# Transposing the exponentials and the attention output by DMA instead of on TensorE

## The edit

The exponentials and the output are split into halves in SBUF before they are transposed: ScalarE writes the high half (`e_high`, and the copy to `o_s[0]`), GpSimd the low half (`e_low`, and the subtraction to `o_s[1]`). Each half of the exponentials is then transposed by two DMA transfers of 256 KB (two head groups each), each half of the output by one of 128 KB, all issued by SyncE's queue in a fixed order. The split tiles lie in weight tiles that are no longer used. The transposes on TensorE, and the PSUM evictions after them, are gone.

The four stages stay, but the product with `v` now runs one period later, in stage f, between the k product and the second y product, and the projection at the end of that period; the scaling by the gate and the scatter follow in a further stage h (`late`, batch t-3), so that one more period stands at the end. The two y products are issued apart from each other, the high half of `y[0]` moves from VectorE to ScalarE, and the PSUM banks are dealt out anew.

```diff
e = sb("e", [P, GROUPS, KC, PICKED])
+        e_s = [w_split[1][p] for p in range(2)]
         e_t = pair("e_t", [P, GROUPS, KC, PICKED])
...
+        o_s = [w_split[0][p][:, TC, :] for p in range(2)]
         o_t = pair("o_t", [P, KC, PICKED])
...
-        ps_xqk = [S[0], S[1]]
-        ps_ot = S[2]
-        ps_z = B[3]
-        ps_picked = S[2][:, 0:2]
-        ps_proj = S[3]
-        ps_alpha = S[3]
+        ps_xt = [B[0], B[1]]
+        ps_xqk = [B[2], B[3]]
+        ps_y = [S[0], B[0]]
+        ps_z = S[1]
+        ps_sel = [S[3], B[0]]
+        ps_picked = B[1][:, 0:2]
+        ps_alpha = S[2]
+        ps_q, ps_k = S[0], S[1]
+        ps_o = [B[2], B[3]]
         ps_scores = S
-        ps_et = S
-        ps_sel = [B[2], B[3]]
-        ps_q, ps_k, ps_v = B[2], B[3], B[0]
-        ps_y = [B[1], B[2]]
-        ps_xt = [B[0], B[1]]
-        ps_msg = [B[1], B[2]]
-        ps_o = [B[3], B[0]]
+        ps_v = B[2]
+        ps_msg = [B[0], B[1]]
+        ps_proj = B[3]
...
+            period(BATCHES + 2, end + 1, 0, gnn=False, attn=False, tail=False, late=True, nxt=False)
...
+            def turn_e(p, b, n, ready):
+                sp.wait_ge(ready, b * GROUPS + 2 * n + 2)
+                sp.dma_start_transpose(e_t[p][:, 2 * n:2 * n + 2, :, :].rearrange("p i j q -> p (i j) q"),
+                                       e_s[p][:, 2 * n:2 * n + 2, :].rearrange("p i q -> p (i q)"))\
+                    .then_inc(e_t_loaded, 16)
+
+            def turn_o(p, b, ready):
+                sp.wait_ge(ready, b + 1)
+                sp.dma_start_transpose(o_t[p][:, :, :], o_s[p]).then_inc(o_t_loaded, 16)
+
+            def period(t, gnn, attn, tail, nxt):
+                if attn:
                     sp.wait_ge(x_mid_ready, (t - 1) * TC + TC)
-                    load_x(t + 1, slot(half, par, -1)[0])
-                if attn:
-                    sp.wait_ge(x_mid_ready, (t - 1) * TC + TC)
-                    buf = slot(half, par, 1)[0]
-                    sp.dma_start(out_view[t - 1], x_mid[buf][:, :, :]).then_inc(out_stored[buf], 16)
-                if gnn and not (isinstance(t, int) and t + 2 >= BATCHES):
+                    sp.dma_start(out_view[t - 1], x_mid[(t - 1) % 2][:, :, :]).then_inc(out_stored[(t - 1) % 2], 16)
+                    if nxt:
+                        load_x(t + 1, (t + 1) % 2)
+                if tail:
+                    turn_e(0, t - 2, 0, e_hi_ready)
+                    turn_e(0, t - 2, 1, e_hi_ready)
+                    turn_e(1, t - 2, 0, e_lo_ready)
+                    turn_e(1, t - 2, 1, e_lo_ready)
+                if gnn and t + 2 < BATCHES:
                     sp.wait_ge(al_masked_ready, t + 1)
-                    load_adj(t + 2, slot(half, par, -2)[0])
+                    load_adj(t + 2, t % 2)
                 if nxt:
-                    turn_x(0, t, slot(half, par, -1)[0], xn_hi_ready)
-                    turn_x(1, t, slot(half, par, -1)[0], xn_lo_ready)
+                    turn_x(0, t, (t + 1) % 2, xn_hi_ready)
+                    turn_x(1, t, (t + 1) % 2, xn_lo_ready)
+                if tail:
+                    turn_o(0, t - 2, o_hi_ready)
+                    turn_o(1, t - 2, o_lo_ready)
...
+            def e_low(b, i):
+                pool.wait_ge(e_hi_ready, b * GROUPS + i + 1)
+                pool.tensor_tensor(e_s[1][:, i, :], e[:, i, :, :].rearrange("p k n -> p (k n)"), e_s[0][:, i, :],
+                                   ALU.subtract).then_inc(e_lo_ready, 1)
...
+                if tail:
+                    for i in range(1, GROUPS):
+                        e_low(t - 2, i)
...
+                    pool.wait_ge(o_hi_ready, t - 2 + 1)
+                    pool.tensor_tensor(o_s[1], o_norm[:, :, :].rearrange("p h d -> p (h d)"), o_s[0], ALU.subtract)\
+                        .then_inc(o_lo_ready, 1)
...
+                if attn:
+                    e_low(t - 1, 0)
...
+            def e_high(b, i):
+                act.wait_ge(e_ready, b * GROUPS + i + 1)
+                act.activation(e_s[0][:, i, :], e[:, i, :, :].rearrange("p k n -> p (k n)"), ACT.Copy)\
+                    .then_inc(e_hi_ready, 1)
...
+                if tail:
+                    e_high(f, 2)
+                    e_high(f, 3)
...
+                    act.wait_ge(o_norm_ready, f * 2 + 2)
+                    act.activation(o_s[0], o_norm[:, :, :].rearrange("p h d -> p (h d)"), ACT.Copy)\
+                        .then_inc(o_hi_ready, 1)
...
-                    exponentials(0)
-                    exponentials(1)
-                    exponentials(2)
-                    exponentials(3)
...
-                    for i in range(GROUPS):
-                        high(e_t[0][:, i, :, :].rearrange("p k n -> p (k n)"), ps_et[i][:, :],
-                             et_psum, a * GROUPS + i + 1, et_hi_ready)
...
+                    exponentials(a, 0)
+                    exponentials(a, 1)
+                    e_high(a, 0)
+                    exponentials(a, 2)
+                    e_high(a, 1)
+                    exponentials(a, 3)
...
-                def split_y0():
-
-                    dve.wait_ge(y_psum, g * TC + 1)
-                    dve.tensor_copy(y[0][:, 0, :], ps_y[0][:, :]).then_inc(y0_hi_ready, 1)
-                    low(y[1][:, 0, :], ps_y[0][:, :], y[0][:, 0, :], y0_hi_ready, g + 1, y_lo_ready)
...
-                    for i in range(GROUPS):
-                        low(e_t[1][:, i, :, :].rearrange("p k n -> p (k n)"), ps_et[i][:, :],
-                            e_t[0][:, i, :, :].rearrange("p k n -> p (k n)"), et_hi_ready,
-                            a * GROUPS + i + 1, et_lo_ready)
...
+                if tail:
+                    pe.wait_ge(v_lo_ready, f + 1)
...
+                    xqk(1).then_inc(xqk_psum, 1)
+                if late:
+                    pe.wait_ge(gated_ready, h + 1)
+                if gnn:
+                    xqk(2)
+                    xqk(3).then_inc(xqk_psum, 1)
+                if attn:
+                    if tail:
+                        pe.wait_ge(e_ready, f * GROUPS + GROUPS)
+                    pe.wait_ge(z_ready, a * TC + TC)
+                    for c in range(TC):
+                        last = pe.transpose(ps_z[:, c * P:c * P + P], z[:, c:c + 1].to_broadcast([P, P]), ident[:, :])
+                    last.then_inc(z_psum, 1)
+                if gnn and not first(t):
+                    y_product(0)
...
+                    picked_product(3, ps_q, q_psum)
...
+                    picked_product(4, ps_k, k_psum)
+                if tail:
+                    pe.wait_ge(e_t_loaded, f * 64 + 64)
+                    for i in range(2):
+                        for n in range(8 * i, 8 * i + 8):
+
+                            at = (n - 8 * i) * 2 * DH
+                            pe.matmul(ps_o[i][:, at:at + 2 * DH], e_t[0][:, n % GROUPS, n // GROUPS, :],
+                                      v[:, n, :, :].rearrange("p s d -> p (s d)"), start=True, stop=False)
+                            last = pe.matmul(ps_o[i][:, at:at + DH], e_t[1][:, n % GROUPS, n // GROUPS, :],
+                                             v[:, n, 0, :], start=False, stop=True)
+                        last.then_inc(o_psum, 1)
+                if gnn:
+                    y_product(1)
...
+                    for j in range(KC):
+                        for n, (l, r) in enumerate(PASSES):
...
                     last.then_inc(scores_psum, 1)
...
+                    if tail:
+                        pe.wait_ge(o_sum_ready, f * 2 + 1)
                     product(ps_v[:, :], KC, lambda p, k: sel_t[p][:, k, :], lambda p, k: w_split[5][p][:, k, :])\
                         .then_inc(v_psum, 1)
                 if gnn:
...
-                if attn:
-                    for i in range(GROUPS):
-                        pe.wait_ge(e_ready, a * GROUPS + i + 1)
-                        for j in range(KC):
-                            last = pe.transpose(ps_et[i][:, j * P:j * P + P], e[:, i, j, :], ident[:, :])
-                        last.then_inc(et_psum, 1)
-                if gnn:
+                    if attn:
+                        pe.wait_ge(z_exp_ready, a + 1)
                     pe.wait_ge(y_lo_ready, g * TC + TC)
                     pe.wait_ge(alpha_lo_ready, g * TC + TC)
                     for c in range(TC):
...
-                if attn:
-                    pe.wait_ge(et_lo_ready, a * GROUPS + GROUPS)
-                    pe.wait_ge(v_lo_ready, a + 1)
-                    for i in range(2):
-                        for h in range(8 * i, 8 * i + 8):
-
-                            at = (h - 8 * i) * 2 * DH
-                            pe.matmul(ps_o[i][:, at:at + 2 * DH], e_t[0][:, h % GROUPS, h // GROUPS, :],
-                                      v[:, h, :, :].rearrange("p s d -> p (s d)"), start=True, stop=False)
-                            last = pe.matmul(ps_o[i][:, at:at + DH], e_t[1][:, h % GROUPS, h // GROUPS, :],
```

(276 more changed lines are left out.)

157 lines of the change are left out of this document (29 added, 128 removed).

## What the kernel has to compute

```python
x = x + gnn(layernorm(x), adj)      # alpha = softmax(mask(relu(q k^T))) over axis 1; alpha @ (x W)
x = x + ffn(layernorm(x))
# ffn: gate = sigmoid(h @ Wg); the 128 tokens with the largest gates are picked
#   q, k, v = picked @ Wq, Wk, Wv      (16 heads of 32)
#   attn = softmax(q k^T / sqrt(32));  o = (attn @ v) @ Wo
#   o * gate is scattered back to the rows of the picked tokens, zero elsewhere
```

## Baseline

| | before |
|---|---|
| time, median of 3 runs | 1153.95 us |
| profiled execution: its time / its span | 1154.3 / 1152.5 us |
| TensorE (PE) busy | 1065.7 us (92%) |
| VectorE (DVE) busy | 918.0 us (80%) |
| ScalarE (ACT) busy | 598.4 us (52%) |
| GpSimd (POOL) busy | 352.3 us (31%) |
| DMA, hardware queue q1: share of 16 engines | 21.3%, 65.81 MB |
| DMA, software queue q0 | 5.7%, 8.39 MB |
| mean granted TensorE clock | 0.985 |

### Its profile

One profiled execution on the slowest core, in us unless ns is written; L12 is line 12 of the kernel. 1 busy time (PEld: TensorE's weight loads), 2 busy tenths in 40 slices (PEclk: granted clock), 3 DMA queues, 4 the chain that ended last, 5 costly groups with the idle time before them and its releaser, 6 DMA issues. The chain is left out here.

```text
span 1152.5 us, 28579 instructions
## 1 busy us (share of the span) xinstructions
PE 1065.7 (92%) x11268; PEld 759.7 (66%) x11268; DVE 918.0 (80%) x2222; ACT 598.4 (52%) x1775; POOL 352.3 (31%) x435
## 2 busy tenths in 40 slices
PE   4778999999999999999999999999999999999984
PEld 1555676777667677766767776667677766767752
DVE  6788878877887888788787878888787888788763
ACT  1373555545555554455555445555544555555443
POOL 2264322333222233322223332232333323223221
PEclk9988999999999999999999999999999999999997
DMA  8211333322232233122313313232222223223110
GB/s 318 55 38 38 74 54 59 75 68 51 64 73 68 41 73 73 46 68 68 73 36 73 73 46 72 64 73 42 67 73 58 60 64 73 54 55 65 29 28 10
DMA packets 100065, 74.65 MB, mean 65 GB/s; under 512 B 67648, under 2 KB 75840, under 8 KB 100032
## 3 DMA queue, kind: packets, MB, share of 16 engines
q1 hardware_dynamic: 95424, 65.81, 21.3%
q0 software_dynamic: 4608, 8.39, 5.7%
HBM read 32.77 MB, written 25.17 MB: 50 GB/s over the span
## 5 line engine op out<-in xcount | busy, mean ns | idle before, releaser
L547 ACT ACTIVATE e<-bank,s_bias,unscale 128x128 f32<-128x128 f32 x512 | 225.0, 467 | 7.2 <-DVE s_bias L824 7.2
L396 POOL TENSOR_TENSOR o_norm<-o_sum,o_rec 128x256 f32<-128x256 f32 x64 | 38.1, 615 | 512.9 <-DVE o_sum L697 512.9
L547 ACT ACTIVATION_READ_ACCUMULATOR e<-bank,s_bias,unscale 128x1 f32 x512 | 110.4, 216 | 0.0
L404 POOL TENSOR_TENSOR xn_s_lo<-xn,xn_s_hi 128x512 f16<-128x512 f32 x64 | 91.9, 1455 | 45.5 <-ACT xn_s_hi L503 45.5
L880 PE MATMUL bank<-sel_t_hi,w_hi 128*128 128x128 f16 x1024 | 98.9, 219 | 2.2 <-DVE sel_t_lo L756 1.7
L880 PE MATMUL bank<-sel_t_hi,w_lo 128*128 128x128 f16 x1024 | 99.0, 219 | 0.0
L880 PE MATMUL bank<-sel_t_lo,w_hi 128*128 128x128 f16 x1024 | 98.9, 219 | 0.0
L446 ACT ACTIVATE xqk_t_hi<-bank 128x512 f16<-128x512 f32 x64 | 38.0, 594 | 107.8 <-PE bank L880 107.7
L820 DVE TENSOR_REDUCE s_max<-bank 128x4 f32<-128x512 f32 x128 | 88.6, 693 | 1.1 <-PE bank L940 1.1
L427 POOL TENSOR_TENSOR w_lo<-xn,w_hi 128x512 f16<-128x512 f32 x62 | 70.4, 1155 | 46.4 <-ACT w_hi L530 46.4
L539 ACT ACTIVATE al_exp<-al_relu,al_bias,unscale 128x256 f32<-128x256 f32 x64 | 37.9, 593 | 86.2 <-DVE al_bias L805 86.2
(11 more groups left out here) (156 smaller groups left out, 2741.0 us busy)
## 6 DMA issues: line engine op xcount, KB each, us to landing
x_in<-in_x SPq DMA_DIRECT2D x32, 512.0 KB, 4.1
out<-x_mid SPq DMA_DIRECT2D x32, 512.0 KB, 4.9
adj_in<-in_adj_t SPq DMA_DIRECT2D x32, 256.0 KB, 2.9
w_raw<-in_gnn_wq_t SPq DMA_DIRECT2D x1, 1024.0 KB, 5.4
w_raw<-in_gnn_wk_t SPq DMA_DIRECT2D x1, 1024.0 KB, 8.3
w_raw<-in_gnn_w SPq DMA_DIRECT2D x1, 1024.0 KB, 11.3
w_raw<-in_wq SPq DMA_DIRECT2D x1, 1024.0 KB, 11.7
w_raw<-in_wk SPq DMA_DIRECT2D x1, 1024.0 KB, 13.8
```

The lines of the kernel that those rows point to most:

```text
L396: pool.tensor_tensor(o_norm[:, 8 * i:8 * i + 8, :], o_sum[:, 8 * i:8 * i + 8, :], o_rec[:, 8 * i:8 * i + 8].unsqueeze(2).to_broadcast([P, ...
L404: pool.tensor_tensor(xn2_s[1][:, c, :], xn2[:, c, :], xn2_s[0][:, c, :], ALU.subtract)\
L547: last = act.activation(e[:, i, j, :], ps_scores[i][:, j * P:j * P + P], ACT.Exp, bias=s_bias[:, h:h + 1], scale=unscale_scores, accum_out ...
```

## Timing with the edit

Run time went up by 7.8%.

The changed kernel takes 1245.18 us (median, 1244.32 to 1245.37, 4 runs) against 1154.6 us before: 1.0784 times the time before, 95% interval 1.0765 to 1.0802. It is 91 us slower.

A forecast was written before the change was run, and what follows sets the result against it. The prediction took TensorE to bound the kernel, busy 32.36 us of a 33.40 us period. It summed 1154 - 77 (30 periods x 2.57) + 10 (the end) = 1087 us, between 1070 and 1118 us.

The forecast's parts named there:

- neither comes near a period: VectorE loses 2.42 and 0.68 us a batch, GpSimd gains about 6.5 beside some 10.2; both stay well below a period.
- The gain on TensorE: Steady periods: 2.57 us of transposes leave TensorE's 32.36, idle time stays about 1.0, so 33.40 us shrinks to some 30.8.
- The count and the end: About 30 periods gain 2.57 us each, 77 us; exposed subtractions and transfers of the last batch give back 10 us.
- The rival that was named: DMA queue: transfers don't overlap, about 39 us a period, kernel about 1320 us; chance of slower in any way 0.13.

## Afterwards

### Why the prediction was wrong

**The main cause.** The change put three subtractions of 128x512 on GpSimd right behind the two that write the low half of the attention layer's input (xn2), at the moment when VectorE writes `pick`, the matrix that selects the routed tokens. GpSimd's chain of five held the first pick until it was over, 5.63 us instead of 0.29, and TensorE, which needs pick next, stood still for 4.15 us a period; after the stall its clock was granted at half. With one wait added, so that GpSimd starts the three subtractions after pick, the changed kernel took 1104.43 us instead of 1245.18, and the period 30.89 us instead of 35.85; this is the run called "with pick freed" below. Leaving the transfers of the exponentials out instead left the time at 1240.38 us, and adding three such subtractions and no transfer to the kernel before made it 59 us slower (1213.27 us). So nearly all of the loss, and the lost gain with it, came from where GpSimd's work was placed, not from the DMA transposes.

**The step that failed: "neither comes near a period".** The prediction added up the work on GpSimd, some 17 us of a period of 31, put nothing on the time for it because the sum fits, and so let TensorE's idle time stay at about 1.0 us a period. The sum was right (16.1 us measured), the idle time was 4.49 us, and VectorE, which was to lose 3.1 us of work a period, was busy 3 us longer. A subtraction on GpSimd is not free for VectorE while it runs, so the moment at which it runs counts and not only its sum. The trace before already had the sign. There `z_junk`, VectorE's product of two SBUF tiles, runs twice per batch, the second time against GpSimd's subtractions of xn2:

```profile
542.05 2.89 POOL L404 TENSOR_TENSOR xn_s_lo<-xn,xn_s_hi 128x512 f16<-128x512 f32 x2 [1.32 <-ACT xn_s_hi L503]
```

```profile
541.68 0.69 DVE L715 SCALAR_TENSOR_TENSOR z_junk<-xn,gate_row 128x512 f16<-128x512 f32 x1
542.29 0.08 DVE L715 DVE_READ_ACCUMULATOR z_junk<-xn,gate_row 128x1 f32 x1
542.29 1.64 DVE L715 SCALAR_TENSOR_TENSOR z_junk<-xn,gate_row 128x512 f16<-128x512 f32 x1
```

The same instruction takes 0.69 and 1.64 us. These subtractions end at 544.94 us, 0.9 us before pick starts. The change moved them too, in lines that the diff above leaves out: GpSimd waits for z_junk first (`pool.wait_ge(z_ready, ...)`), and it issues the scatter ahead of them. So z_junk then averages 685 ns, but the subtractions of xn2 meet pick, even before the three of the exponentials follow.

The Trainium skill, in its page "SBUF — State Buffer", section "Who interferes with whom", says that VectorE's `tensor_scalar` and its instructions with two SBUF inputs can use ports that GpSimd shares, and that whichever starts first keeps the other out "for the whole instruction". The traces agree that pick (a `tensor_scalar` in SBUF) is kept out while `cmp_junk`, which has one of its two operands in PSUM and runs beside the same chain, keeps its 0.48 us; but in the changed kernel the wait went on over five instructions of GpSimd, not one.

**The gain on TensorE was right.** The prediction took 2.57 us of transposes off TensorE's 32.36 us a period and left about 1.0 us idle, for a period of 30.8 us. With pick freed the period had 29.71 us of busy time, 1.18 us idle and a length of 30.89 us. In the changed kernel as it stands the same work took 31.36 us because of the clock, 1.65 us more, and 4.49 us were idle, 4.15 of them for pick: 31.36 + 4.49 = 35.85. So with the one wait the forecast of the gain would have held, and 1104.43 us lies in the predicted range; but that is another kernel than the one that was predicted.

**The count and the end were off by less.** The stores of the residual stand 33.42 us apart before, 35.85 after and 30.90 with pick freed, over 26 steady periods, where the prediction counted 30. From the last of those stores to the end of the span it is 113.4 us before and 127.6 us with pick freed, so the longer emptying of the pipeline costs 14 us, where the prediction estimated 10. With pick freed this adds up: 26 x 2.52 = 65.5 us gained, 14.2 lost at the end, 0.7 at the start, 50.6 in all, and the spans differ by 50.7. In the changed kernel itself it is 26 x 2.43 = 63 us lost in the steady periods, 4.4 at the start and 22.3 at the end.

**The rival that was named was the wrong one.** The prediction's way to a slower kernel was a DMA queue that can't overlap its transfers, for 1320 us. The transfers overlap: with pick freed, their median times from issue to landing add up to 37.6 us a period, and a period lasts 30.89. With nearly twice the DMA share in a period (0.51 against 0.28 before), TensorE's weight loads there waited 0.3 us for a transfer in two periods, and its matmuls not at all.

### What to carry to other kernels

When work moves to an engine that has time to spare, look at what runs on its neighbour at that moment: a GpSimd subtraction in SBUF can hold up a VectorE instruction in SBUF, and the wait shows as a longer duration, not as idle time. So compare the mean duration of the same instruction on the same shape between two traces, above all of those that the diff doesn't touch; a short instruction on the path to TensorE should not meet a chain on GpSimd, and one wait that moves the chain behind it can be worth more than the work that was saved.

### What the runs showed of the hardware

How long VectorE is kept out seems to depend on how GpSimd's instructions follow each other. In the changed kernel the five subtractions overlap in the records (they start at 504.91, 506.03, 507.15, 508.26 and 509.37 us and last 1.70 to 1.74 us each), and pick got in at none of their ends. In the kernel before with three subtractions added (1213.27 us), those three start 1.11 us apart and last 1.15, and VectorE got in once at each end. That the overlap makes the difference is what the two traces suggest; it wasn't tried by itself, and the two chains differ in one more thing: the overlapping one stands right behind the issue of the scatter on GpSimd (503.68 to 505.31 us), the other ahead of it.

Being kept out isn't always paid for. `alpha_hi`, another `tensor_scalar` on VectorE, rose from 351 to 1140 ns in the changed kernel, 51 us over the run, against GpSimd's subtractions of xn. With pick freed (1104.43 us) it still took 1139 ns, and the period came out as forecast, at 30.89 us.

The clock fell after a stall of 4.1 us in each period, and cost 1.65 us a period on top of it. With the stall gone (1104.43 us) it was granted at 1.00 from 171 to 974 us, all through the steady periods. The Trainium skill, in its page "TensorE: Matmul & The Clock Gate", section "HAM oscillation — how this bites in real kernels", describes clock lost after a wait that recurs in every round of a loop; the trace agrees, with 0.50 granted from 511.4 to 513.4 us behind the stall.
